# One feed-forward chunk per slot, the upper stack loaded in two pieces, and batch 0's maxima turned before the score matmuls

## The diff under test

`T_GH` gives each of the 16 chunks a slot of its own: chunks 0 to 5 move one slot ahead, and chunks 6 to 15 stay, so that chunks 5 and 6 no longer share slot 19 of an iteration, and chunk 0 joins the second V projection in slot 13. The two PSUM banks of the chunks trade places, with the waits that follow from it. The upper stack (heads 8 to 15) of the next batch is issued as two pieces of four heads: the first before V is stored, the second where the whole was; each has a semaphore, and `scores_max` waits for a piece where its group of heads begins. For batch 0, all four turns of the maxima are placed ahead of the slot's score matmuls on TensorE and ahead of its maxima on VectorE, where only the first one was.

```diff
--- before.py
+++ after.py
@@ -67,7 +67,7 @@
     T_OP = (T_OT + 3, T_OT + 4)
     T_SQ2, T_XN2, T_XT2, T_H2, T_HH2, T_HL2 = [T_OT + n for n in (6, 7, 8, 9, 10, 10)]
 
-    T_GH = [T_OT + 13 + n - (n > 5) for n in range(NCH)]
+    T_GH = [T_OT + 12 + n for n in range(NCH)]
     T_DOWN = [t + 2 for t in T_GH]
     T_BIAS = T_OT + 17
     Z_TERN = (18, 19, 20, 21, 22, 24, 25)
@@ -229,10 +229,10 @@
 
         def turn_bank(b, g):
 
-            return gen[(2 if b == 0 else 1, 2, 1, 0)[g]]
+            return gen[(2 if b == 0 else 0, 2, 1, 0)[g]]
 
         def gh_bank(b, n):
-            return gen[0] if b == B - 1 else gen[n % 2]
+            return gen[0] if b == B - 1 else gen[(n + 1) % 2]
         qkv_bank = [smb[1], stb[0], stb[1]]
 
 
@@ -240,7 +240,7 @@
         tab_mm tab_copy tab2_mm tab2_copy stack_first first_qh first_qm first_kh first_km first_kl qkv_t qkv_hi qkv_lo row_mm row_copy row_ob alpha_stored kones
         wt_t wt_hi wt_lo cur_set cur2_set
         xa_load xr_load al_load sq1 ms1 rs1 xn1 xt1 h32_1 hh1 hl1
-        qk_mm qk_h qk_r qk_m qk_l v_mm v_h parts0_st parts1_st v_st stack0_ld stack1_ld v0_ld v1_ld
+        qk_mm qk_h qk_r qk_m qk_l v_mm v_h parts0_st parts1_st v_st stack0_ld stack1_ld stack2_ld v0_ld v1_ld
         smax_mm smax shift_t shift_c shift_st shift_ld
         st_mm exp_ pv_mm o_raw o_tr o_rec o_norm
         o_t oh ol oproj xt_ x1_ x1b sq2 ms2 rs2 xn2 xt2 h32_2 hh2 hl2
@@ -250,6 +250,7 @@
         sq3 ms3 rs3 xn3 xt3 h32_3 hh3 hl3 g_mm v2_mm gelu hmul amax qscale q32_ qi_ q_t q_tc d_mm final
         """.split()
         s = {n: sem(n) for n in names}
+        STACK = ("stack_first", "stack0_ld", "stack1_ld", "stack2_ld")
 
         def need(eng, name, per, b, k):
 
@@ -385,12 +386,12 @@
                 sp.dma_start(cw[:, NFIRST + i, :, :], w[n].rearrange("(k p) c -> p k c", p=P)).then_inc(s["cond2_load"], 16)
             sp.dma_start(obrow[:, :], w["out_b"].rearrange("(o d) -> o d", o=1).broadcast_to([B, D])).then_inc(s["ob_load"], 16)
 
-            def stack(b, tile):
+            def stack(b, tile, p0=0, p1=2):
 
                 for n in range(2):
                     need_sp(f"parts{n}_st", 16 * KD, b, 16 * (tile + 1))
 
-                pieces = ((0, GROUP, "stack_first"), (GROUP, HT, "stack0_ld")) if tile == 0 else ((0, HT, "stack1_ld"),)
+                pieces = ((0, GROUP, STACK[2 * tile]), (GROUP, HT, STACK[2 * tile + 1]))[p0:p1]
                 for h0, h1, name in pieces:
                     need_sp("st_mm", 2 * STEPS, b - 1, 4 * (tile * HT + h1))
                     for st, which, parts in ((qst, 0, Q_PARTS), (kst, 1, K_PARTS)):
@@ -491,6 +492,8 @@
                     store_parts(nxt, 3)
                 if here:
                     shift(i, 3)
+                    if prep:
+                        stack(nxt, 1, 0, 1)
                 if prep:
                     need_sp("v_h", TT // 2, nxt, TT // 2)
                     sp.dma_start(v_d[bass.ds(nxt, 1), :, :, :, :].rearrange("o p t h w -> p (o t h w)"), v3[:, :, :, :]).then_inc(s["v_st"], 16)
@@ -504,7 +507,7 @@
                     sp.wait_ge(s["row_ob"], 1)
                     sp.dma_start(alpha_d, arow[:, :]).then_inc(s["alpha_stored"], 16)
                 if here and prep:
-                    stack(nxt, 1)
+                    stack(nxt, 1, 1, 2)
                 if i == B - 1:
 
                     sp.wait_ge(s["v_st"], 16 * B)
@@ -1035,13 +1038,15 @@
                     for b, m in stream(z, T_PV + 2):
                         if m % (2 * KT) == 2 * KT - 1:
                             heads_out(b, m // (2 * KT))
-                    if i == -1 and z == T_TURN[0]:
-                        shift_parts(0, 0)
+                    for g, t in enumerate(T_TURN):
+                        for b in at(z, t):
+                            if b == 0:
+                                shift_parts(b, g)
                     for b, m in stream(z, T_MAX):
                         maxima(b, 2 * m)
                     for g, t in enumerate(T_TURN):
                         for b in at(z, t):
-                            if (b, g) != (0, 0):
+                            if b > 0:
                                 shift_parts(b, g)
                     for n, t in enumerate(T_GH):
                         for b in at(z, t + 1):
@@ -1257,7 +1262,7 @@
 
             def scores_max(b, n):
 
-                for first, name in ((0, "stack_first"), (TT * GROUP, "stack0_ld"), (TT * HT, "stack1_ld")):
+                for first, name in ((TT * GROUP * g, STACK[g]) for g in range(NG)):
                     if n == first:
                         need(pe, name, 192, b, 192)
                 if (b, n) == (0, 0):
@@ -1271,7 +1276,7 @@
                     pe.wait_ge(s["wt_lo"], len(WG))
                 if g == 0 and b > 0:
                     need(pe, "a_", NCH, b - 2, 12)
-                    need(pe, "qk_r", 2 * KD, b, 2 * KD)
+                    need(pe, "v_h", TT // 2, b, 1)
                 if g == 1:
                     need(pe, "yt", 2, b - 2, 2)
                     if b == 0:
@@ -1280,7 +1285,7 @@
                     need(pe, "xt_", 2, b - 1, 1)
                     need(pe, "qk_r", 2 * KD, b + 1, 2)
                 if g == 3:
-                    need(pe, "a_", NCH, b - 1, 3)
+                    need(pe, "a_", NCH, b - 1, 4)
                     need(pe, "v_h", TT // 2, b + 1, 1)
                 need(pe, "smax", 2 * STEPS, b, TT * GROUP * (g + 1))
                 pe.transpose(turn_bank(b, g)[0:GROUP * TT, 0:P], negmax[:, g * GROUP:(g + 1) * GROUP, :].rearrange("p h t -> p (h t)"), ident[:, :]).then_inc(s["shift_t"], 1)
@@ -1362,6 +1367,8 @@
                 c, j = n // KF, n % KF
                 if n == 0:
                     need(pe, "hl2", KD, b, KD)
+                    need(pe, "qk_r", 2 * KD, b + 2, 3)
+                if n == 1:
                     need(pe, "v_h", TT // 2, b + 2, 1)
                 need(pe, "a_", NCH, b, n if b == B - 1 else n - 1)
                 for k2 in range(2):
@@ -1419,8 +1426,9 @@
                 at, stream = timeline(i, *there)
                 for z in range(STEPS):
                     turned = [(b, g) for g, t in enumerate(T_TURN) for b in at(z, t)]
-                    if (0, 0) in turned:
-                        shift_turn(0, 0)
+                    for b, g in turned:
+                        if b == 0:
+                            shift_turn(b, g)
                     for b, m in stream(z, T_MAX):
                         scores_max(b, 2 * m)
                     for b, m in stream(z, T_ST):
```

## The program it belongs to

```python
# x: (8, 512, 256), cond_256: (8, 64)
# part 1
x = x + a_alpha * attention(ada_rmsnorm(x, t, attn_gamma_w, attn_beta_w), W_q, W_k, W_v, W_o)
h = ada_rmsnorm(x, t, ffn_gamma_w, ffn_beta_w)
x = x + f_alpha * (silu(h @ gate_w.T) * (h @ hidden_w.T) @ out_w.T + out_b)
# part 2
h = x * ((cond @ norm_w.T + 1.0) * rsqrt(mean(x * x) + EPS))
val, gate = split(h @ up_w.T, 2)
h = val * gelu(gate)
return act_quant(h) @ weight_quant(down_w).T + x
```

## Baseline

| what | value |
|---|---|
| median time of 3 runs | 1107.0 us (1106.47 to 1108.77) |
| the profiled execution | 1111.97 us, span 1109.9 us |
| TensorE matmul (PE) busy | 1039.5 us, 94% of the span |
| TensorE weight load (PEld) busy | 719.9 us, 65% |
| VectorE (DVE) busy | 771.1 us, 69% |
| ScalarE (ACT) busy | 562.0 us, 51% |
| GpSimd (POOL) busy | 346.8 us, 31% |
| chain that ended last, by engine | PE 75%, DMA 8%, DVE 6% |
| granted TensorE clock, mean | 0.977 of full speed |

### Its profile

The page is one execution under the profiler, slowest core; times in us unless marked ns, Lnnn a source line. Parts: engine busy times, 40 slices in busy tenths (PEclk is TensorE's granted clock), DMA queues, the critical chain, the costliest instruction groups (busy, mean ns, idle before and its releaser), DMA issues.

```text
span 1109.9 us, 19253 instructions
## 1 busy us (share of the span) xinstructions
PE 1039.5 (94%) x6775; PEld 719.9 (65%) x6775; DVE 771.1 (69%) x1557; ACT 562.0 (51%) x1260; POOL 346.8 (31%) x414
## 2 busy tenths in 40 slices
PE   7779889999999999999899999988989999899997
PEld 6324246755775675677467657754878778788775
DVE  5657776678568757966875786677647787466775
ACT  5246656557566655755575566456552333132221
POOL 2401123324242333324133323211332443243331
PEclk9679989999999999999999999999999999999998
DMA  8363524163316315230641533070310111002111
GB/s 261 129 104 112 114 79 135 39 112 101 111 23 127 116 59 106 90 127 12 102 153 59 61 100 131 15 149 20 97 53 29 59 55 32 29 30 63 58 54 38
DMA packets 89375, 92.71 MB, mean 84 GB/s; under 512 B 11856, under 2 KB 86616, under 8 KB 88256
## 3 DMA queue, kind: packets, MB, share of 16 engines
q1 hardware_dynamic: 87248, 89.59, 30.6%
q10 hardware_dynamic: 2032, 1.90, 0.6%
HBM read 61.68 MB, written 29.78 MB: 82 GB/s over the span
## 4 chain that ended last, share of the span: by engine, by line
PE 75%; DMA 8%; DVE 6%; issue 4%; SPq 4%; POOL 1%; ACT 1%; POOLq 0%; DVEq 0%; ACTq 0%
PE gen L1178 30%; PE core L1178 13%; PE pvb L1308 9%; PE core L1267 8%; PE core L1296 7%; DMA kst<-parts_d 6%; SPq L357 4%; PE gen L1520 2%; DVE negmax L936 2%; PE gen L1252 1%; PE pvb L1512 1%; PE pvb L1316 1%; DMA parts_d<-qk 1%; DMA shift_d<-shift 1%; DVE qs L1128 1%
## 5 line engine op out<-in xcount | busy, mean ns | idle before, releaser
L936 DVE TENSOR_REDUCE negmax<-core 128x1 f32<-128x512 f32 x512 | 339.4, 685 | 181.5 <-PE core L1267 180.4
L719 ACT ACTIVATE p<-core 128x512 f32<-128x512 f32 x512 | 278.8, 599 | 147.2 <-PE core L1296 145.9
L1267 PE MATMUL core<-kst,qst 96*128 96x512 bf16 x512 | 201.0, 395 | 36.4 <-DVE negmax L936 18.3
L1178 PE MATMUL gen<-hs,wgh 128*128 128x256 f32 x1536 | 217.6, 292 | 9.6 <-DVE a L993 9.6
L1178 PEld LDWEIGHTS gen<-hs,wgh 128*128 128x128 f32 x1536 | 193.3, 189 | 47.0 <-DVE a L993 14.7
L1178 PE MATMUL core<-wup,hp 128*128 128x512 f32 x768 | 190.6, 397 | 0.9 <-POOL hp L659 0.9
L610 POOL TENSOR_TENSOR a<-a 128x256 fp32r<-128x256 f32 x128 | 94.7, 740 | 289.1 <-ACT a L737 286.6
L1296 PE MATMUL core<-qst,kst 99*128 99x512 bf16 x512 | 157.6, 384 | 2.4 <-DMA qst<-shift_d 1.1
L1178 PEld LDWEIGHTS core<-wup,hp 128*128 128x128 f32 x768 | 140.0, 189 | 29.2 <-issue 0.9
L1267 PEld LDWEIGHTS core<-kst,qst 96*128 96x128 bf16 x512 | 49.5, 97 | 123.4 <-DVE negmax L936 51.7
L1308 PE MATMUL pvb<-p,vst 128*32 128x512 f32 x1024 | 128.0, 619 | 0.0
(11 more groups left out here) (159 smaller groups left out, 1230.6 us busy)
## 6 DMA issues: line engine op xcount, KB each, us to landing
parts_d<-qk SPq DMA_DIRECT2D x30, 384.0 KB, 2.7
v_d<-v SPq DMA_DIRECT2D x8, 1024.0 KB, 4.0
vst<-v_d SPq DMA_DIRECT2D x16, 512.0 KB, 4.8
qst<-parts_d SPq DMA_DIRECT2D x96, 64.0 KB, 2.3
qst<-parts_d SPq DMA_DIRECT2D x48, 128.0 KB, 4.4
kst<-parts_d SPq DMA_DIRECT2D x48, 128.0 KB, 7.5
kst<-parts_d SPq DMA_DIRECT2D x91, 64.0 KB, 2.3
xr<-in_x_dram SPq DMA_DIRECT2D x8, 512.0 KB, 4.1
```

Of the source, the lines that this page charges most:

```text
L719: act.activation(p32[:, ring(b, m), k * S:(k + 1) * S], stb[k], ACT.Exp, scale=SCALE).then_inc(s["exp_"], 1)
L936: dve.tensor_reduce(negmax[:, n // TT, n % TT:n % TT + 1], smb[n % 2], AX_X, ALU.max, negate=True).then_inc(s["smax"], 1)
L1178: last = pe.matmul(out_, l, r, start=start and i == 0, stop=stop and i == len(passes) - 1, **kw)
L1267: pe.matmul(smb[n % 2], qst[0:KROWS, h, q * P:(q + 1) * P], kst[0:KROWS, h, :], start=True, stop=True).then_inc(s["smax_mm"], 1)
```

## Timing with the edit

Faster: a run takes 2.4% less time than it did.

The kernel after the change took 1080.3 us (median of 4 runs, 1078.6 to 1085.5) against 1107.2 us before. The ratio is 0.976, 95% interval 0.973 to 0.979: faster by 27 us. The profiled execution after took 1085.45 us with a span of 1083.4 us, beside 1111.97 us and 1109.9 us before, so the two traces differ by 26.5 us, which is what has to be found in them.

The account below looks back on a forecast made before the run. TensorE was taken as the bound; 9.9 us of later stack waits, 3 us for batch 0 and 6.4 us of chunk waits made 19 us, less 3 to 4 us returning: some 15 us, 1092 us, range 1085 to 1101 us.

Parts of the forecast that it names:

- the rest is in the last batch, which keeps one bank, and I count nothing for it: TensorE's waits for VectorE's chunk product: 6.4 of 9.6 us counted as won, the last batch's remainder as nothing.
- only time in which it stands still can be won: Whole kernel: TensorE's matmuls are busy for 94% of the span and unchanged in number, so only its waits can shrink.
- The seven later stack waits: TensorE's waits where the upper stack is first read, after the first 140 us: 9.9 us, to go nearly whole.
- 3 to 4 us to come back: VectorE's maxima, mostly around the same slots: TensorE waits 18.3 us for them already; 3 to 4 us expected to return.
- the slot with two chunks: The chunk after the pair waits 0.92 us for VectorE's product; one chunk per slot removes seven such waits, 6.4 us.
- The turns of batch 0: Batch 0's maxima turned first: TensorE waits for the last maximum three times, the way to the scores shortens; counted zero.
- batch 0's upper stack: A 4.8 us wait in the first 140 us: first piece is half the bytes, so 3 us estimated won.

## Afterwards

### Why the prediction was wrong

The direction was right, the size was not: a gain of 15 us, 1092 us with a range of 1085 to 1101, was forecast; 1080.3 us was measured, 27 us less than before. The main cause of the 27 us is that TensorE, which is busy for 94% of the span, no longer stands still for the stack and for the second of two chunks in one slot, and no longer runs at half its clock behind the longest of these stops. In the profiled executions, 26.5 us apart, it stood still for 19.7 us less and was busy for 6.8 us less, with the same 6775 matmuls. The clock over all executions agrees: its mean was 0.979 before (36 executions) and 0.985 after (5). What the clock lacked, times the span, is 23.5 and 16.6 us, and the difference of this estimate is 6.9 us. The 12 us that the forecast missed are for the most part these 7 us of clock and 4.1 us of waits in the last batch. Done alone, spreading the chunks made the kernel 13 us faster (ratio 0.988), splitting the upper stack's load 15 us (0.987), and turning batch 0's maxima first changed nothing (1.000); the first two together gave the whole, 0.976.

**The step that failed: "the rest is in the last batch, which keeps one bank, and I count nothing for it."** The prediction took the row of TensorE's waits for the chunks' product, 9.6 us in 8 waits, counted 6.4 us of it and left the last batch out. With only that batch's chunks spread, the kernel took 1100.7 us against 1108.5, 7 us of the 27. In that batch all chunks use one PSUM bank, so a chunk waits for the product of the chunk before it. TensorE stood twice, for 1.99 us at the second of the two chunks in one slot and for 2.07 us two chunks later, and after the first stop it ran at half clock for some 4 us. With a slot for each chunk both waits went and the clock stayed at 1.00 there: from that batch's first attention output to the end TensorE stood still for 5.2 us less and was busy for 2.6 us less. The two waits were 4.1 of the row's 9.6 us; the prediction priced the six short ones, 5.5 us, as seven, and dropped the two longest. The chain through one bank gained more from spacing (7 us in one batch) than the batches with two banks, whose waits were 0.92 us each.

**The second step that failed: "only time in which it stands still can be won".** By this a wait was priced at its own length, and the clock was put at nothing. The seven later stack waits were counted as 9.9 us, one for one. In the batch where the wait was 4.3 us long, splitting the load shortened the iteration by 7.3 us. With the wait left in place but filled with 30 matmuls of no use, that iteration was still 2.7 us shorter, since the clock stayed at full speed behind it: the filled wait shows that about 3 us of the 7 were the clock's price and not the wait's. By the same measure the short stack waits were overpriced: in the next five iterations, splitting the load alone gained 0.3 us (known to some 2 us) where the waits had been 4.5 us. Waits for the maxima's trip through DRAM, 1.9 and 1.7 us, appeared behind them in two of the five, and behind the longer one the clock fell to half.

**The third: "3 to 4 us to come back" at VectorE's maxima.** That wait is 7.5 us in the six middle iterations before and after, to the tenth. What came back was the maxima's trip through DRAM, 3.1 us in two of these iterations; the row of such waits stood at 1.1 us before and was not in the sum. The amount was near by luck, the place was wrong.

**What held.** Of the slot with two chunks, the wait of 0.92 us went in each of six iterations, 5.5 us. The stack's waits went from 16.3 to 1.8 us. The turns of batch 0, counted as zero, were zero. For batch 0's upper stack 3 us were estimated; the first 132 us of the trace got 4.4 us shorter, but that stretch took 130.8 to 136.3 us in five kernels that load this stack whole, so its share is known only to a few microseconds. Its wait of 4.8 us is gone in all three kernels that load it in two pieces; the 1.8 us that are left belong to the first load, which is unchanged.

What stays open is why the trip of the maxima is late in some iterations and not in others; no run tried to move it. The trace after the change shows which part of it is late: from the issue of its store to the issue of its load it took 4.8 and 5.3 us in the two of the middle iterations with such a wait (the second of an iteration's four trips), and 3.0 to 3.5 us in the four others behind the first.

### What to carry to other kernels

Where TensorE is the bound, look at how fast it runs behind a wait, not only at how long it waits: compare the duration of one known group of matmuls right behind the stop with the same group elsewhere, and price the stop as the wait plus the time that the slow stretch loses. Read a row of waits by its longest entries and find where those stand before leaving any of it out; here the serial chain on one bank was where spacing paid most for each batch. And when a load is brought forward, look for the next transfer that was hidden behind it.

### What the runs showed of the hardware

The clock fell to half behind stops of quite different lengths: 4.30 us (0.50 in the next windows) and 1.99 us (0.61 and 0.53) in the kernel before, and, in the kernel after, a wait of 1.80 us for the maxima's trip. TensorE's timeline there:

```profile
525.76 1.77 PE L1183 MATMUL gen<-wo,hs 128*128 128x256 f32 x12
...
529.57 0.61 PE L1301 MATMUL core<-qst,kst 99*128 99x512 bf16 x2 [1.80 <-DMA qst<-shift_d]
...
530.04 3.11 PE L1183 MATMUL gen<-wo,hs 128*128 128x256 f32 x12
```

Behind that wait, 12 matmuls of the output projection took 3.11 us and not 1.77 (granted clock 0.52 and 0.63 in the next windows of 2 us). Another stop, of 2.07 us in the tail before the change, was followed by matmuls at full speed (1.65 us for 12, clock 1.00). With only the stack's load split, the clock fell behind a wait of 1.86 us (0.50) and stayed at 1.00 behind one of 1.69 us. So the length of one stop alone did not tell whether the clock would fall. Through one such event the iteration with the wait of 1.80 us took 100.1 us where its quickest neighbours took 96.5, 1.8 us of it in standing still and 1.7 us in busy time. And TensorE need not do useful work to keep its clock: with 30 transposes of the identity in a stop of 4.3 us it was granted 1.00 throughout.
